# Two instruction queues of a split-precision MLP written in another order

## The chip, the cores and the metric

One core of a Trainium2 chip runs the kernel. The metric is the device time of one execution in microseconds (us). Before the change it is 2071.3 us, the median of three runs (2071.11 to 2071.33).

## The reference

The input is 32 sequences of 64 tokens with 512 features in float32. Four layers follow one another: two transformer-like blocks (L0, L2), each followed by an adapter (L1, L3). One block and one adapter, cut to what is computed:

```python
q, k, v = x @ Wq, x @ Wk, x @ Wv
attn = softmax(q @ k.T * V ** -0.5)
attn_out = (attn @ v) @ Wp + bp
cms_out = gelu(attn_out @ cW1 + cb1) @ cW2 + cb2 + one_hot(target_codes)
concat = concatenate([attn_out, cms_out], -1)                 # 1024 features
modifier = gelu(concat @ mW1 + mb1) @ mW2 + mb2               # hidden size 2048
x = clip(x + cms_out + modifier, 0.0, 1.0)

h = gelu(x @ W_down[role] + b_down[role])                     # adapter
x = layernorm(x + h @ W_up[role] + b_up[role]) * gamma[role] + beta[role]
```

## The kernel before

**Passes and units.** Each half of the batch (1024 tokens) goes through two block-and-adapter layers, so there are four passes `p`, each with the same sequence of work. The two MLPs of a block are cut into 16 units of 256 hidden features: units 0 to 7 are the first MLP, 8 to 15 the second (the "modifier"). The change lies in `second_unit`, which ScalarE and VectorE each run for the units 9 to 15. `fast(u)` is true for the units 9 to 14.

**Split precision.** Every matmul operand is held as a high part and a low part. ScalarE writes the high part (`ACT.Copy` into fp32r), VectorE writes the low part (`minus`, line 1408: operand minus high part), and a product is three matmuls (high-high, high-low, low-high). So for each weight block and each hidden activation there is a ScalarE instruction and then a VectorE instruction, and a matmul waits for the second.

**Strassen form.** In the units that are not `plain`, the first matrix of a unit is multiplied in seven products P1 to P7 (`terms`), and in the fast units the second one too (`fast_down`). The operands that are sums are made as follows:

- `combine` (GpSimd, lines 606, 608, 610, 613) makes the sums of weight blocks of the first matrix for unit u, `combine_down` (lines 622, 624, 625, 628) those of the second matrix. Line 606 may start when the weights of unit u have landed, line 610 when `weight_part(u, P5)` is done on VectorE, line 613 when `weight_part(u, P2)` is, and line 628 when `low_part(u, P5)` is.
- `weight_part(u, i)` splits a block of the first matrix, `split_part` (ScalarE) and `low_part` (VectorE) a block of the second.
- `hidden(u, H..)` applies Gelu on ScalarE and splits the result; `hidden_sum` (VectorE, line 1639) makes the sums of activations, `split_sum` (ScalarE) and `low_sum` (VectorE) split them.
- `make_z22` (line 1659) and `make_z12` (line 1664) finish two quadrants of the hidden layer from PSUM; Gelu H11 waits for the first and Gelu H01 for the second.
- `fast_add(u, i)` (VectorE, line 1653) adds a product of the second matrix from PSUM to `acc`; `add` (lines 1674, 1677) does so in the units that are not fast, and `add_x` (line 1690) adds the input tokens.

**Order of TensorE.** For a unit u whose predecessor is fast, `mlps` issues seven products of unit u and, between them, seven of unit u-1: `terms` P1, `fast_down` P5, `terms` P5, `fast_down` P3, `terms` P6, `fast_down` P1, `terms` P2, `fast_down` P6, `terms` P7, `fast_down` P7 and P2, `terms` P4, `fast_down` P4, `terms` P3. One of `terms` is 12 matmuls of 128x512, one of `fast_down` is 6. `fast_down(u-1, P3)` accumulates into the same PSUM banks as P5, and so waits until `fast_add(u-1, P5)` has read them; `fast_down(u-1, P1)` waits in the same way for `fast_add(u-1, P3)`, and `fast_down(u-1, P5)` for `low_sum(u-1, P5)`:

```python
pe.wait_ge(acc_done, {P5: a0 - (1 if fast(u - 1) else 2), P3: a0 + 1, P1: a0 + 2, P7: a0 + 3, P4: a0 + 4}[i])
```

**Order of the other engines.** Every engine executes its own queue in program order, written out by hand, and waits at each instruction for the semaphores of its inputs. Only these orders decide when an instruction runs. The SyncE queue loads the weights of unit u+1 (`w1m`) after VectorE's `weight_part(u, P3)`, and those of the second matrix (`w`) after the last `low_part` of the unit before.

Of the kernel before, what the change touches and what calls it, by code (L numbers as in the profile page):

```python
# [52 lines left out]
P1, P2, P3, P4, P5, P6, P7 = range(7)  # L53
MADE = (P1, P5, P2, P6, P7, P4, P3)
PLACE = {i: n for n, i in enumerate(MADE)}
H00, H11, H10, H01 = range(4)
# [25 lines left out]
def cond_seq_kernel(nc, x_in, fuse_in, c1_in, c2_in, m1_in, m2_in, down_in, up_in, roles_in, rows_in, bias_in, ids_in, out):  # L82
    with ExitStack() as ctx:
# [200 lines left out]
        def fast(u):  # L284
            return u in FAST
# [739 lines left out]
        def _(act):  # L1025
# [106 lines left out]
            def weight_part(p, u, i):  # L1132
                n, e = UNITS * p + u, strassen(p, u)
                if i in (P1, P6):
                    act.wait_ge(w1_loaded, 16 * (n + 1))
                if i in (P5, P6, P7, P3) and not plain(u):
                    act.wait_ge(w1_sums, 4 * e + {P5: 1, P7: 2, P6: 3, P3: 4}[i])
                if u == NG:
                    if i == P2:
                        act.wait_ge(prod[P1], e)  # L1140
                elif u == 1:
                    if i in PLAIN_ORDER:
                        act.wait_ge(quad_done, quads(p, 0, H01 if i in (P6, P7) else H11))
                elif u > NG:
                    place = turn(u, i)
                    if place < 0:
                        act.wait_ge(prod[P7], strassen(p, NG))
                    elif place < W1_SLOTS:
                        act.wait_ge(quad_done, quads(p, 1, H01 if place < 2 else H11))
                    else:  # L1150
                        row = place - W1_SLOTS + 2
                        act.wait_ge(prod[UP[row % 7]], strassen(p, NG + 1 + row // 7) + 1)
                elif u:
                    act.wait_ge(prod[i], e)
                elif p:
                    act.wait_ge(up_done, 8 * p)
                nc.scalar.activation(slot(u, i)[:, HI, :], w_source(u, i), ACT.Copy).then_inc(s_hi[i], 1)  # L1157
# [10 lines left out]
            def split_part(p, u, *which):  # L1168
                for i in which:
                    f, place = fasts(p, u), part_turn(u, i)  # L1170
                    if i in (P1, P2, P4):
                        act.wait_ge(w2_loaded, 16 * (UNITS * p + u + 1))
                    else:
                        act.wait_ge(w2_sums, 4 * f + {P5: 1, P6: 2, P7: 3, P3: 4}[i])
                    if place < W2_SLOTS:
                        act.wait_ge(prod[P5], strassen(p, NG + 1) + 1)
                    else:
                        row = place - W2_SLOTS
                        act.wait_ge(dn_done, dn_at(p, FAST[0] + row // 7) + row % 7 + 1)
                    nc.scalar.activation(part(u, i)[:, HI, :], part_source(i), ACT.Copy).then_inc(d_hi, 1)  # L1180

            def split_sum(p, u, *which):
                for i in which:
                    act.wait_ge(ht_made, 4 * fasts(p, u) + SUMS.index(i) + 1)
                    nc.scalar.activation(h_operand(i, HI), h_sum(i), ACT.Copy).then_inc(ht_hi, 1)
# [14 lines left out]
            def copy_p5(p, u):  # L1200
                act.wait_ge(prod[P5], strassen(p, u) + 1)
                act.wait_ge(h_hi[H11], UNITS * p + u)
                nc.scalar.activation(zt[:, 2, :], bank_c(u)[:, :], ACT.Copy).then_inc(p5_copied, 1)
# [90 lines left out]
            def second_unit(p, layer, u):  # L1294

                then = fast(u - 1)
                if then:
                    weight_part(p, u, P2)
                    hidden(p, layer, u - 1, H01)
                    copy_p1(p, u)  # L1300
                    split_sum(p, u - 1, P4)
                    split_part(p, u - 1, P2)
                    weight_part(p, u, P7)
                copy_p5(p, u)
                if then:
                    split_part(p, u - 1, P4)
                weight_part(p, u, P4)
                copy_u2(p, u)
                weight_part(p, u, P3)
                if then:  # L1310
                    copy_down(p, u - 1)
                hidden(p, layer, u, H00)
                if fast(u):
                    split_part(p, u, P5)
                    weight_part(p, u + 1, P1)
                    hidden(p, layer, u, H11)
                    split_part(p, u, P3)
                    weight_part(p, u + 1, P5)
                    split_part(p, u, P1, P6)
                    hidden(p, layer, u, H10)  # L1320
                    split_sum(p, u, P5)
                    weight_part(p, u + 1, P6)
                    split_sum(p, u, P7, P6)
                    split_part(p, u, P7)
                else:
                    adapter_part(p, 0)
                    hidden(p, layer, u, H11)
                    adapter_part(p, 1)
                    down_part(p, u)
                    hidden(p, layer, u, H10)  # L1330
                    up_part(p, 0)
                    hidden(p, layer, u, H01)

            for half in range(HALVES):
                for layer in range(LAYERS):
                    p = 2 * half + layer
# [69 lines left out]
        def _(dve):  # L1406
# [196 lines left out]
            def weight_part(p, u, i):  # L1603
                dve.wait_ge(s_hi[i], units(p, u, i) + 1)
                minus(slot(u, i)[:, LO, :], w_source(u, i), slot(u, i)[:, HI, :]).then_inc(s_lo[i], 1)
# [151 lines left out]
            def second_unit(p, layer, u):  # L1757

                then = fast(u - 1)
                if then:  # L1760
                    fast_add(p, u - 1, P5)
                    weight_part(p, u, P2)
                    hidden_sum(p, u - 1, P4)
                    low_part(p, u - 1, P7, P2)
                    low_sum(p, u - 1, P7)
                    fast_add(p, u - 1, P3)
                    low_part(p, u - 1, P4)
                    weight_part(p, u, P7)
                    hidden(p, u - 1, H01)
                    low_sum(p, u - 1, P6)  # L1770
                    weight_part(p, u, P4)
                    weight_part(p, u, P3)
                    low_sum(p, u - 1, P4)
                else:
                    weight_part(p, u, P4)
                    weight_part(p, u, P3)
                    add(p, layer, u - 1, 0, *range(KC))
                if fast(u):
                    if then:
                        fast_add(p, u - 1, P6)  # L1780
                        low_part(p, u, P5)
                        make_z22(p, u)
                        fast_add(p, u - 1, P7)
                        weight_part(p, u + 1, P1)
                        low_part(p, u, P3)
                    else:
                        low_part(p, u, P5)
                        make_z22(p, u)
                        weight_part(p, u + 1, P1)
                        low_part(p, u, P3)  # L1790
                        add(p, layer, u - 1, 1, *range(KC))
                    weight_part(p, u + 1, P5)
                    if then:
                        fast_add(p, u - 1, P2)
                    low_part(p, u, P1, P6)
                    hidden_sum(p, u, P5)
                    hidden_sum(p, u, P6)
                    hidden_sum(p, u, P7)
                    low_sum(p, u, P5)
                    if then:  # L1800
                        fast_add(p, u - 1, P4)
                    make_z12(p, u)
                    weight_part(p, u + 1, P6)
                    hidden(p, u, H00)
                    hidden(p, u, H11)
                    add_x(p, layer, u)
                else:
                    fast_add(p, u - 1, P6)
                    hidden(p, u, H00)
                    make_z22(p, u)  # L1810
                    fast_add(p, u - 1, P7)
                    adapter_part(p, 0)
                    fast_add(p, u - 1, P2)
                    adapter_part(p, 1)
                    hidden(p, u, H11)
                    down_part(p, u)
                    hidden(p, u, H10)
                    fast_add(p, u - 1, P4)
                    up_part(p, 0)
                    make_z12(p, u)  # L1820
                    hidden(p, u, H01)
                    add_x(p, layer, u)
# [154 lines left out]
```

## Time and profile before

| what | value |
|---|---|
| median of three runs | 2071.3 us |
| the profiled execution | 2071.11 us, span 2069.2 us |
| busy TensorE / VectorE / ScalarE / GpSimd | 2048.5 / 1513.9 / 1020.3 / 356.0 us |
| mean granted TensorE clock | 0.999 |
| first pass, unit 10 begins on TensorE | 331.44 us |
| first pass, unit 11 begins on TensorE | 362.68 us |

The span is the time from the first to the last instruction of the profiled execution; the execution's own time is 1.9 us longer. The busy time of an engine is the time in which it executed something other than waits, branches and the issue of transfers. In the rows of a timeline the first number is the start in us from the start of the span, the second the duration; a number in brackets at the end is the idle time of the engine just before, with what ended it. Instructions on one engine overlap a little: a VectorE instruction of 128x512 lasts 0.68 us, and the next one starts 0.60 us after it.

### The profile page before, as it was taken

Reading aid. Unit: us, or ns where it says so; the run is one execution under the profiler, and the core shown is the slowest. Engines: PE = TensorE matmul, PEld = TensorE weight load, DVE = VectorE, ACT = ScalarE, POOL = GpSimd, SP = SyncE. Lnnn points to the kernel's source line nnn. Section 1 sums busy time; section 2 is a strip of 40 time slices with the busy share of each in tenths; the row PEclk is TensorE's granted clock in tenths of the full one; section 3 lists DMA queues with packets and bytes.
Section 4 is the critical chain, followed back from the end, with each engine's and each line's share of the span. In section 5 each row is a group of like instructions: output and inputs, shape, how many; then the busy total and the mean of one; then the engine's idle time right before and its main releaser. Section 6 shows DMA issues by size and latency. Waiting matters only on the chain.

```text
span 2069.2 us, 27672 instructions
## 1 busy us (share of the span) xinstructions
PE 2048.5 (99%) x9500; PEld 1692.9 (82%) x9500; DVE 1513.9 (73%) x2353; ACT 1020.3 (49%) x1844; POOL 356.0 (17%) x378
## 2 busy tenths in 40 slices
PE   8999999999999999999999999999999999999998
PEld 7888887888788888788888888788888888878886
DVE  6576677888767666888877666788876766768877
ACT  5464454555356444555435544555534645445552
POOL 0011112321101102232000110223100111032211
PEclk9999999999999999999999999999999999999999
DMA  7411211212321121112460112022342011111143
GB/s 286 164 31 41 72 46 62 72 62 107 143 82 40 53 73 50 46 62 72 174 209 31 43 60 74 28 72 72 109 157 93 13 59 52 67 61 61 47 142 93
DMA packets 42377, 169.77 MB, mean 82 GB/s; under 512 B 5625, under 2 KB 9721, under 8 KB 34809
## 3 DMA queue, kind: packets, MB, share of 16 engines
q1 hardware_dynamic: 42096, 167.97, 23.4%
q8 instruction: 80, 1.31, 0.3%
q14 instruction: 57, 0.46, 0.1%
q10 hardware_dynamic: 144, 0.03, 0.0%
HBM read 146.97 MB, written 21.01 MB: 81 GB/s over the span
## 4 chain that ended last, share of the span: by engine, by line
PE 93%; DVE 4%; issue 1%; ACT 1%; DMA 0%; SPq 0%; DVEq 0%; ACTq 0%
PE psum L664 83%; PE psum L989 2%; PE psum L952 2%; PE psum L761 1%; PE psum L739 1%; PE psum L992 1%; PE psum L965 1%; DVE acc L1677 0%; DVE fpart L1408 0%; DVE acc L1674 0%; PE psum L977 0%; DVE wdp L1408 0%; PE psum L955 0%; PE psum L762 0%; PE psum L741 0%
## 5 line engine op out<-in xcount | busy, mean ns | idle before, releaser
L664 PE MATMUL psum<-hs,wd 128*128 128x512 f32 x1920 | 448.2, 390 | 0.5
L664 PEld LDWEIGHTS psum<-hs,wd 128*128 128x128 f32 x1920 | 360.2, 188 | 76.7 <-DVE acc L1677 2.2
L664 PE MATMUL psum<-cop,wsm 128*128 128x512 f32 x1416 | 354.8, 389 | 0.0
L664 PE MATMUL psum<-aop,wsm 128*128 128x512 f32 x1320 | 333.2, 390 | 0.0
L664 PE MATMUL psum<-aop,wsc 128*128 128x512 f32 x1320 | 311.4, 390 | 0.0
L664 PEld LDWEIGHTS psum<-cop,wsm 128*128 128x128 f32 x1416 | 265.9, 188 | 55.0
L664 PEld LDWEIGHTS psum<-aop,wsm 128*128 128x128 f32 x1320 | 247.9, 188 | 51.5
L664 PEld LDWEIGHTS psum<-aop,wsc 128*128 128x128 f32 x1320 | 247.6, 188 | 51.3
L1653 DVE TENSOR_TENSOR acc<-psum,acc 128x1024 f32<-128x1024 f32 x144 | 175.8, 1221 | 87.1 <-PE psum L664 86.9
L1677 DVE TENSOR_TENSOR acc<-psum,acc 128x512 f32<-128x512 f32 x256 | 167.6, 685 | 84.2 <-PE psum L664 84.1
L1408 DVE TENSOR_TENSOR hs<-hs_raw,hs 128x512 fp32r<-128x512 f32 x256 | 178.4, 705 | 43.5 <-ACT hs_raw L1229 43.4
L1228 ACT ACTIVATE hs<-psum,bias 128x512 fp32r<-128x512 f32 x120 | 82.1, 684 | 237.2 <-PE psum L664 237.2
L664 PE MATMUL psum<-hs,wdp 128*128 128x512 f32 x576 | 147.4, 392 | 7.7 <-issue 6.2
L1228 ACT ACTIVATE hs<-zt,bias 128x512 fp32r<-128x512 f32 x112 | 81.0, 724 | 128.8 <-PE psum L664 87.6
L664 PEld LDWEIGHTS psum<-hs,wdp 128*128 128x128 f32 x576 | 107.2, 188 | 34.0 <-issue 12.3
L1157 ACT ACTIVATE wsm<-w1m 128x512 fp32r<-128x512 f32 x156 | 96.1, 622 | 38.0 <-DMA w1m<-m_in 38.0
L1408 DVE TENSOR_TENSOR wsm<-w1m,wsm 128x512 fp32r<-128x512 f32 x156 | 110.7, 726 | 0.9 <-ACT wsm L1157 0.9
L664 PE MATMUL psum<-t,wdp 128*128 128x512 f32 x432 | 109.7, 390 | 0.0
L1659 DVE TENSOR_TENSOR zt<-psum,zt 128x512 f32<-128x512 f32 x56 | 38.7, 692 | 80.4 <-PE psum L664 80.4
L664 PEld LDWEIGHTS psum<-t,wdp 128*128 128x128 f32 x432 | 81.1, 188 | 16.8
L606 POOL TENSOR_TENSOR comb<-w1c 128x256 f32<-128x256 f32 x28 | 21.5, 767 | 420.7 <-DMA w1c<-c_in 420.7
L664 PE MATMUL psum<-fw,xs 128*128 128x512 f32 x384 | 93.1, 395 | 0.0
(191 smaller groups left out, 3027.2 us busy)
## 6 DMA issues: line engine op xcount, KB each, us to landing
w1m<-m_in SPq DMA_DIRECT2D x32, 1024.0 KB, 4.9
w1c<-c_in SPq DMA_DIRECT2D x32, 512.0 KB, 3.5
w<-c_in SPq DMA_DIRECT2D x32, 512.0 KB, 3.6
w<-m_in SPq DMA_DIRECT2D x32, 512.0 KB, 3.5
gains<-roles_in SPq DMA_DIRECT2D x30, 512.0 KB, 4.6
fw<-fused SPq DMA_DIRECT2D x6, 2048.0 KB, 10.2
fused<-fw SPq DMA_DIRECT2D x4, 2048.0 KB, 7.5
xmid<-x SPq DMA_DIRECT2D x4, 2048.0 KB, 6.6
```

Source lines behind the costliest of these rows:

```text
L606: nc.gpsimd.tensor_tensor(st, w_block(u, 1, 0), w_block(u, 1, 1), ALU.add).then_inc(w1_sums, 1)
L664: mm = nc.tensor.matmul(out, lhs(a), rhs(b), start=(start and n == 0), stop=(stop and n == total - 1), skip_group_check=reopened)
L739: nc.tensor.matmul(out, tq[:, j // 2, HI, j % 2, i * P:(i + 1) * P], xs[:, :, j, tile], start=(j == 0), stop=False)
L761: nc.tensor.matmul(out, val[:, HI, v_cols], val[:, :, p_cols], start=True, stop=False)
L952: nc.tensor.matmul(out, tokens, wdn_flat[:, bass.ds(role * (2 * KC * BN) + (c * KC + k) * BN, BN)], start=(b == 0 and k == 0 and a == c), ...
L989: nc.tensor.matmul(u_bank[i % 3][:, :], tokens, wup_flat[:, bass.ds(role * (4 * V) + (c * 2 + k) * V, V)], start=False, stop=False)
L1157: nc.scalar.activation(slot(u, i)[:, HI, :], w_source(u, i), ACT.Copy).then_inc(s_hi[i], 1)
L1228: nc.scalar.activation(hs[:, b, HI, m, :], h_source(h, u), ACT.Gelu, bias=b1)
L1408: return nc.vector.tensor_tensor(out, a, hi.bitcast(F32), ALU.subtract)
L1653: nc.vector.tensor_tensor(dst, bank, dst, ALU.add).then_inc(acc_done, 1)
L1659: nc.vector.tensor_tensor(zt[:, 2, :], bank_b()[:, :], zt[:, 2, :], ALU.add).then_inc(z22_done, 1)
L1677: nc.vector.tensor_tensor(dst, d_out[o][:, :], dst, ALU.add).then_inc(acc_done, 1)
```

## The change

The change rewrites the order of the calls in `second_unit` of ScalarE and of VectorE. No instruction is added or removed, no wait and no operand changes, and the orders of TensorE, GpSimd and SyncE stay. On ScalarE the split of P3 of the second matrix moves ahead, right behind that of P5, and `weight_part(u + 1, P6)` moves ahead of `split_sum(u, P5)`; `weight_part(u, P7)` and `weight_part(u, P4)` each go ahead of the split that preceded them, and `split_part(u, P7)` goes between two `split_sum`. On VectorE most calls move; `make_z12` and the low part of H00 go from the end of a unit into the next one.

```diff
@@ second_unit on ScalarE
                     copy_p1(p, u)
                     split_sum(p, u - 1, P4)
+                    weight_part(p, u, P7)
                     split_part(p, u - 1, P2)
-                    weight_part(p, u, P7)
                 copy_p5(p, u)
+                weight_part(p, u, P4)
                 if then:
                     split_part(p, u - 1, P4)
-                weight_part(p, u, P4)
                 copy_u2(p, u)
...
                 hidden(p, layer, u, H00)
                 if fast(u):
-                    split_part(p, u, P5)
+                    split_part(p, u, P5, P3)
                     weight_part(p, u + 1, P1)
                     hidden(p, layer, u, H11)
-                    split_part(p, u, P3)
                     weight_part(p, u + 1, P5)
                     split_part(p, u, P1, P6)
                     hidden(p, layer, u, H10)
+                    weight_part(p, u + 1, P6)
                     split_sum(p, u, P5)
-                    weight_part(p, u + 1, P6)
+                    split_part(p, u, P7)
                     split_sum(p, u, P7, P6)
-                    split_part(p, u, P7)
@@ second_unit on VectorE
                 then = fast(u - 1)
                 if then:
+                    make_z12(p, u - 1)
+                    weight_part(p, u, P2)
+                    hidden(p, u - 1, H00)
+                    low_sum(p, u - 1, P7)
+                    hidden_sum(p, u - 1, P4)
                     fast_add(p, u - 1, P5)
-                    weight_part(p, u, P2)
-                    hidden_sum(p, u - 1, P4)
-                    low_part(p, u - 1, P7, P2)
-                    low_sum(p, u - 1, P7)
-                    fast_add(p, u - 1, P3)
-                    low_part(p, u - 1, P4)
+                    low_sum(p, u - 1, P6)
                     weight_part(p, u, P7)
                     hidden(p, u - 1, H01)
-                    low_sum(p, u - 1, P6)
-                    weight_part(p, u, P4)
-                    weight_part(p, u, P3)
+                    low_part(p, u - 1, P2)
                     low_sum(p, u - 1, P4)
+                    fast_add(p, u - 1, P3)
+                weight_part(p, u, P4)
+                if then:
+                    low_part(p, u - 1, P4)
+                weight_part(p, u, P3)
+                if then:
+                    fast_add(p, u - 1, P6)
                 else:
-                    weight_part(p, u, P4)
-                    weight_part(p, u, P3)
                     add(p, layer, u - 1, 0, *range(KC))
                 if fast(u):
+                    low_part(p, u, P5, P3)
+                    make_z22(p, u)
+                    weight_part(p, u + 1, P1)
                     if then:
-                        fast_add(p, u - 1, P6)
-                        low_part(p, u, P5)
-                        make_z22(p, u)
                         fast_add(p, u - 1, P7)
-                        weight_part(p, u + 1, P1)
-                        low_part(p, u, P3)
+                        fast_add(p, u - 1, P2)
                     else:
-                        low_part(p, u, P5)
-                        make_z22(p, u)
-                        weight_part(p, u + 1, P1)
-                        low_part(p, u, P3)
                         add(p, layer, u - 1, 1, *range(KC))
                     weight_part(p, u + 1, P5)
-                    if then:
-                        fast_add(p, u - 1, P2)
                     low_part(p, u, P1, P6)
                     hidden_sum(p, u, P5)
                     hidden_sum(p, u, P6)
                     hidden_sum(p, u, P7)
+                    weight_part(p, u + 1, P6)
                     low_sum(p, u, P5)
+                    hidden(p, u, H11)
                     if then:
                         fast_add(p, u - 1, P4)
-                    make_z12(p, u)
-                    weight_part(p, u + 1, P6)
+                    add_x(p, layer, u)
+                    low_part(p, u, P7)
+                else:
                     hidden(p, u, H00)
-                    hidden(p, u, H11)
-                    add_x(p, layer, u)
-                else:
-                    fast_add(p, u - 1, P6)
-                    hidden(p, u, H00)
+                    adapter_part(p, 0)
                     make_z22(p, u)
                     fast_add(p, u - 1, P7)
-                    adapter_part(p, 0)
                     fast_add(p, u - 1, P2)
```

## Rows read from the trace of the kernel before

**Rows 1.** The page: busy time, share of the span, instructions

```profile
PE 2048.5 (99%) x9500; PEld 1692.9 (82%) x9500; DVE 1513.9 (73%) x2353; ACT 1020.3 (49%) x1844; POOL 356.0 (17%) x378
```

**Rows 2.** Stretches of the first pass: length, busy time by engine, then PEclk

```profile
334.00:345.00 11.00, 9.07 (x39) 6.74 (x38) 10.97 (x16) 7.53 (x15) 1.70 (x2) 1.00 0.00 0
345.00:506.00 161.00, 161.00 (x711) 133.37 (x712) 132.34 (x189) 87.48 (x158) 42.18 (x40) 1.00 0.25 86
```

**Rows 3.** Waits of TensorE: total us, times, longest us

```profile
PE psum L664 <- issue: 6.2, 4, 1.6
```

**Rows 4.** Timeline of TensorE, units 10 and 11

```profile
332.80 1.52 PE L664 MATMUL psum<-cop,wsm 128*128 128x512 f32 x6
335.88 1.63 PE L664 MATMUL psum<-hs,wdp 128*128 128x512 f32 x6 [1.55 <-issue]
...
340.19 1.61 PE L664 MATMUL psum<-hs,wdp 128*128 128x512 f32 x6
...
344.90 1.62 PE L664 MATMUL psum<-hs,wdp 128*128 128x512 f32 x6 [0.38 <-DVE acc L1653]
...
369.48 1.52 PE L664 MATMUL psum<-hs,wdp 128*128 128x512 f32 x6
```

**Rows 5.** Timeline of VectorE, from unit 9 into unit 10

```profile
332.98 1.59 DVE L1639 TENSOR_TENSOR zt<-hs_raw 128x512 f32<-128x512 f32 x1
...
335.10 0.68 DVE L1408 TENSOR_TENSOR hs<-hs_raw,hs 128x512 fp32r<-128x512 f32 x1
...
338.82 1.23 DVE L1653 TENSOR_TENSOR acc<-psum,acc 128x1024 f32<-128x1024 f32 x1
```

**Rows 6.** Timeline of VectorE, from unit 10 into unit 11

```profile
350.71 1.22 DVE L1653 TENSOR_TENSOR acc<-psum,acc 128x1024 f32<-128x1024 f32 x1 [2.02 <-PE psum L664]
...
353.36 0.69 DVE L1659 TENSOR_TENSOR zt<-psum,zt 128x512 f32<-128x512 f32 x1 [1.09 <-PE psum L664]
354.79 1.23 DVE L1653 TENSOR_TENSOR acc<-psum,acc 128x1024 f32<-128x1024 f32 x1 [0.74 <-PE psum L664]
...
359.53 0.69 DVE L1639 TENSOR_TENSOR hs_raw<-t_raw,hs_raw 128x512 f32<-128x512 f32 x1
...
367.03 1.22 DVE L1653 TENSOR_TENSOR acc<-psum,acc 128x1024 f32<-128x1024 f32 x1 [0.68 <-PE psum L664]
...
368.77 0.68 DVE L1639 TENSOR_TENSOR t_raw<-hs_raw,zt 128x512 f32<-128x512 f32 x1
369.37 1.52 DVE L1408 TENSOR_TENSOR wdp<-w,wdp 128x256 fp32r<-128x256 f32 x1
```

**Rows 7.** Timeline of GpSimd, units 9 to 11

```profile
331.68 2.34 POOL L610 TENSOR_TENSOR comb<-comb,w1m 128x512 f32<-128x512 f32 x1 [7.84 <-DVE wsm L1408]
...
352.35 0.74 POOL L628 TENSOR_TENSOR comb<-w,comb 128x256 f32<-128x256 f32 x1 [1.44 <-DVE wdp L1408]
353.12 1.30 POOL L606 TENSOR_TENSOR comb<-w1m 128x512 f32<-128x512 f32 x1
354.49 1.29 POOL L608 TENSOR_TENSOR w1m<-w1m 128x512 f32<-128x512 f32 x1
...
368.94 1.67 POOL L613 TENSOR_TENSOR w1m<-w1m,comb 128x512 f32<-128x512 f32 x1 [10.00 <-DVE wsm L1408]
```

**Rows 8.** Timeline of ScalarE, unit 10

```profile
350.44 0.42 ACT L1180 ACTIVATE wdp<-comb 128x256 fp32r<-128x256 f32 x1
...
358.80 0.69 ACT L1229 ACTIVATE t_raw<-psum,bias 128x512 f32<-128x512 f32 x1 [1.94 <-PE psum L664]
```

**Rows 9.** TensorE behind an idle stretch at the start

```profile
31.96 18.21 PE L664 MATMUL psum<-fpart 128*128 128x512 f32 x72 [2.93 <-DVE fw L1408]
```

**Rows 10.** The stretches behind it, columns as in rows 2

```profile
32.00:33.00 1.00, 1.00 (x4) 0.82 (x5) 1.00 (x3) 1.00 (x2) 0.00 (x0) 0.76 0.40 131
33.00:36.00 3.00, 3.00 (x9) 2.32 (x8) 3.00 (x4) 1.72 (x4) 0.00 (x0) 0.51 0.41 131
```

## The prediction

> **What bounds the kernel now.** I read the page first: TensorE is busy for 99% of the span [rows 1]. An order of the other engines' queues can then gain only where TensorE waits, and it loses as soon as an operand comes late. Next I read the stretches of one pass. Across units 9 to 15 TensorE is idle only in 334 to 345 us, the start of unit 10; from 345 to 506 us it is busy for all 161 us, with VectorE busy for 132.3 [rows 2]. The timeline of TensorE shows what is lost. The product that starts at 332.80 would end at 334.16 (six matmuls take 1.36, from the step of the rows), but `fast_down(9, P5)` starts at 335.88: 1.72 us. `fast_down(9, P3)` starts at 340.19 and `fast_down(9, P1)` at 344.90 [rows 4]. From 334.16 to 344.90 are 10.74 us, the work in it is 1.36 + 2.72 + 1.36 + 2.72 = 8.16, so unit 10 loses 2.58 us. The largest of them is there four times, once a pass [rows 3]. So 4 x 2.58 = 10.3 us (0.5%) is all there is to gain.
>
> From the timelines of VectorE, ScalarE and GpSimd I took the dates of one steady unit (10 into 11), since the pattern repeats every 28.56 us (7 x 2.72 + 7 x 1.36). Two facts matter. `fast_down(10, P3)` starts at 369.48 [rows 4] and needs `fast_add(10, P5)`, which ran from 367.03 to 368.25 [rows 6]. The release takes 0.14 to 0.15 us: 338.82 + 1.23 = 340.05, and TensorE went at 340.19 [rows 4, 5]. So the add must start by 369.48 - 0.15 - 1.22 = 368.11: slack 1.08 us.
>
> Second, VectorE and GpSimd hold each other up. Line 613 on GpSimd started at 368.94, while VectorE had just begun an instruction with both inputs in SBUF (368.77); it took 1.67 instead of 1.30, and VectorE's next one, a split of 128x256, took 1.52 instead of 0.41 [rows 6, 7]. It ended at 370.89, 0.28 us behind GpSimd's. The same shows at 332.98: 1.59 instead of 0.69, beside a line 610 of 2.34 [rows 5, 7]. But lines 606 and 608, at 353.12 and 354.49, lie beside `make_z22` (353.36) and a `fast_add` (354.79), which read one input from PSUM, and all four keep their usual length [rows 6, 7]. So an instruction with two SBUF inputs waits for a GpSimd instruction in progress, and one with a PSUM input does not.
>
> The Trainium skill says the same (SBUF — State Buffer, "Who interferes with whom"): an instruction of VectorE with two SBUF inputs contends with a GpSimd one that reads SBUF, one with at most one SBUF input does not. By it the orders before hide lines 606 and 608 under PSUM reads, and the new order takes that away; without the rule the sum below would be 2074.
>
> **The change part by part.** *Unit 9 into 10.* VectorE's `low_part(9, P3)` no longer sits behind Gelu H11, so the four `add` of unit 8 and `weight_part(10, P5)` come about 2.7 us earlier, and GpSimd's line 610 with them. I find `low_sum(9, P5)` done at about 333.8 where it was 335.78; TensorE needs it by 334.0, so the 1.72 us go. But `fast_add(9, P5)`, 338.82 before, now has ahead of it: H11, `add_x`, `low_part` P7, `make_z12`, `weight_part` P2, H00, `low_sum` P7 and `hidden_sum` P4. From 333.74 these take 7 x 0.60 + 0.33, plus about 1.1 for line 613 which starts behind `weight_part` P2 (as in [rows 6, 7]): it starts at 339.4 and `fast_down(9, P3)` at 340.75, 2.5 us later than the 338.24 that it could. `fast_down(9, P1)` then starts at 344.9, as before. Unit 10: net 0.
>
> *The steady units.* I keep TensorE at its dates of before and lay VectorE's new order along them. Steps are start to start: 0.60 for 128x512, 0.33 for 128x256, 1.14 for a `fast_add`.
>
> - `fast_add(9, P6)` 350.71 [rows 6] and `low_part(10, P5)` 351.85, as before; its high part is there (350.44 [rows 8]).
> - `low_part(10, P3)` is next and needs line 628, which waits for the instruction just named and ends at 353.09, and then ScalarE's split, 353.17 to 353.57. So VectorE comes to it at 353.61. Line 606 has started at 353.12 (as before [rows 7]; its weights land no later, since `weight_part(10, P3)`, which their load waits for, comes about 1 us earlier), ends at 354.42, and blocks it: it ends at 354.71 instead of 354.02.
> - `make_z22` 354.63 (353.36 before). The matmul that needs it starts at 355.88, so no stall. Gelu H11 is 1.3 us later, with no one waiting.
> - `weight_part(11, P1)` 355.23, blocked by line 608 (354.57 to 355.87): it ends at 356.42.
> - `fast_add` P7 356.34, P2 357.48, `weight_part(11, P5)` 358.62 (1.75 later than before).
> - `low_part` P1 and P6, `hidden_sum` P5 at 359.89; it was 359.53, set by Gelu H10 at 358.80 + 0.69 [rows 6, 8]. Line 610 falls here from 359.38 on. As in 331.68 to 334.02 it holds up a `hidden_sum`: P6 ends at 362.3 instead of 361.0.
> - `hidden_sum` P7 362.21, `weight_part` P6, `low_sum` P5, H11 (4 x 0.60), `fast_add(9, P4)` 364.61, `add_x` 365.93 (it waits for the add's end), `low_part` P7 366.53, `make_z12` 366.86, `weight_part(11, P2)` 367.46, H00 368.06.
> - `low_sum` P7 368.66 is blocked by line 613 (368.60 to 369.90) and ends at 370.45; `hidden_sum` P4 370.37; `fast_add(10, P5)` 370.97 to 372.19.
>
> `fast_down(10, P3)` starts at 372.34 instead of 369.48: 2.86 us, and 0.10 for the first matmul behind a wait (1.46 for six in unit 10, 1.36 later [rows 4]). That is 2.95. Nothing gives it back: the queue catches up while TensorE runs on, waits for `fast_add` P6 again, and the next unit repeats it. Of the four parts of the delay the order alone makes 0.46 (without any blocking the add would start at 368.57, against 368.11); lines 606, 608, 610 and 613 make the other 2.4.
>
> *The rest.* ScalarE's moves wait nowhere longer than VectorE (49% busy [rows 1]). SyncE's loads follow `weight_part(u, P3)` (earlier) and `low_part(u-1, P4)` (some 0.4 us later; their first use on ScalarE stays at 350.44 [rows 8], which Gelu H00 sets). In unit 15 `adapter_part(0)` goes ahead of `make_z22`; that ends 0.1 us from its date, cost 0 to 0.1. If that cover is gone, it costs up to the 1.14 us of one such instruction a pass.
>
> *Clock.* The one idle stretch of TensorE as long as these, 2.93 us, was followed by about 3.4 us at half clock, that is at 1.2 instead of 2.4 GHz [rows 9, 10]: lost 0.24 + 3 x 0.49 = 1.7 us. After the 1.72 us stall the clock stayed at 1.00 [rows 2]. The new stalls of 2.5 to 2.9 us lie nearer to the first. Bounds: none of the 24 stalls draws one (0) or all do (41 us). I take one in four, 10 us.
>
> **Sum.** Five units (11 to 15) x 2.95 = 14.8 us a pass, unit 10 net 0: 4 x 14.8 = 59. With the clock 69. The profiled execution took 2071.1, 0.2 below the median: 2140.
>
> **Rivals.**
>
> - *Blocked, but less.* If lines 606 and 608 miss VectorE's SBUF instructions (line 628 answering sooner, say), lines 610 and 613 remain: about 1.9 us a stall, 20 stalls less 1 to 2 us gained in each unit 10: 2071 + 38 - 6 = 2103. For it: dates within 0.5 us decide. Against: line 606 follows line 628 at once (352.35 + 0.74, 353.12 [rows 7]), and `low_part` P3 depends on line 628 too.
> - *No blocking at all.* The order alone: 20 x 0.56 = 11.2, less 4 x 2.0 in unit 10: 2074, no change that can be told. Against: [rows 5 to 7].
> - *Faster.* The point that decides is the start of `fast_add(u-1, P5)`. If it comes by 368.11 in the frame above, that is if the fourteen instructions from `hidden_sum` P5 on take 8.6 us instead of the 11.1 that I have, no stall is left and unit 10 gives all back: 2071 - 10 = 2061. For it: the 1.72 us stall is the largest there is, and the new order surely removes it. Against: even unblocked they are 0.46 us late.
> - *More clock.* Every second stall or more with half clock: 2150 to 2171.
>
> **How the numbers follow.** Chances: as summed, with few to half of the stalls drawing half clock, 0.52 (2120 to 2152); more clock 0.10; blocked less 0.20 (2080 to 2120); no blocking 0.07; faster 0.11. Likeliest 2140. The range leaves out faster and half of "no blocking": 2074 to 2168. The likeliest case's own range is 2120 to 2152. A measurement of this kernel tells apart about 0.2% (4 us). Faster 0.11, same 0.06, slower 0.83.
>
> **What would show it.** In the profile after: no idle of TensorE before `fast_down(9, P5)`; in each of units 10 to 15 an idle stretch of 2 to 3 us ended by VectorE's line 1653, before the first `fast_down` that follows 12 matmuls of `terms` P5; line 1408 instructions of 128x256 at 1 us and more beside line 606; longer lines 610 and 613. PEclk below 1.00 in 345 to 506 us would show the clock's part. I am wrong if VectorE reaches `fast_add` P5 in time, or if lines 606, 608 and 610 fall into its waits.

## The result and the profile after

The new order takes 2140.7 us (median of four runs, 2136.4 to 2142.9), where the order before takes 2071.3: the ratio is 1.0332, with a 95% interval of 1.0314 to 1.0350. The change costs 69 us.

The profiled execution of after took 2135.3 us (span 2133.4), 64.2 us over the profiled one of before. It is shorter than each of the four, so what follows compares it with the profiled execution of before only. The waits of TensorE say where most of that went. Columns: total us, times, longest us.

```profile
PE psum L664 <- DVE acc L1652: 55.9, 24, 3.1
...
PE psum L664 <- DVE zt L1658: 2.1, 3, 1.2
```

Line numbers behind the diff are one lower: 1652 is `fast_add`, 1658 `make_z22`, 1407 `minus`, 1638 `hidden_sum`. The wait at the start of unit 10 of [rows 3] is gone, and 24 new ones stand there, one for each of the units 10 to 15 in four passes. The first two on the timeline of TensorE:

```profile
338.19 1.62 PE L664 MATMUL psum<-hs,wdp 128*128 128x512 f32 x6 [1.24 <-DVE acc L1652]
...
369.26 1.62 PE L664 MATMUL psum<-hs,wdp 128*128 128x512 f32 x6 [2.22 <-DVE acc L1652]
```

Both are `fast_down` P3, behind 12 matmuls of `terms` P5. In the stretches of the first pass (columns as in [rows 2]) TensorE is busy for 149.9 of the 161 us that it filled before:

```profile
334.00:345.00 11.00, 9.76 (x44) 7.76 (x43) 9.55 (x15) 6.83 (x12) 2.86 (x1) 1.00 0.08 20
345.00:506.00 161.00, 149.91 (x658) 122.69 (x657) 126.75 (x172) 80.59 (x147) 44.70 (x40) 1.00 0.21 68
```

VectorE's first three rows lie at the start of unit 10; the others go from unit 10 into unit 11, the stretch of [rows 6]. Unit 10 begins on TensorE at 329.99 and unit 11 at 360.07, 1.45 and 2.61 us below the dates of before. The 1.45 us come from the start of the execution, where after has no stretch at half clock; the rest was gained in unit 10.

```profile
335.03 0.68 DVE L1407 TENSOR_TENSOR hs<-hs_raw,hs 128x512 fp32r<-128x512 f32 x1
335.63 0.68 DVE L1407 TENSOR_TENSOR t<-t_raw,t 128x512 fp32r<-128x512 f32 x1
336.23 0.68 DVE L1638 TENSOR_TENSOR t_raw<-hs_raw,zt 128x512 f32<-128x512 f32 x1
...
350.96 0.42 DVE L1407 TENSOR_TENSOR wdp<-comb,wdp 128x256 fp32r<-128x256 f32 x1 [1.30 <-ACT wdp L1180]
351.31 0.68 DVE L1658 TENSOR_TENSOR zt<-psum,zt 128x512 f32<-128x512 f32 x1
351.95 1.23 DVE L1407 TENSOR_TENSOR wsm<-w1m,wsm 128x512 fp32r<-128x512 f32 x1
...
356.30 1.51 DVE L1407 TENSOR_TENSOR wdp<-comb,wdp 128x256 fp32r<-128x256 f32 x1
357.73 0.68 DVE L1638 TENSOR_TENSOR hs_raw<-t_raw,hs_raw 128x512 f32<-128x512 f32 x1
...
365.00 0.68 DVE L1407 TENSOR_TENSOR hs<-hs_raw,hs 128x512 fp32r<-128x512 f32 x1
365.60 1.78 DVE L1407 TENSOR_TENSOR t<-t_raw,t 128x512 fp32r<-128x512 f32 x1
...
367.90 1.21 DVE L1652 TENSOR_TENSOR acc<-psum,acc 128x1024 f32<-128x1024 f32 x1
```

And GpSimd, which answers to [rows 7]:

```profile
335.19 2.86 POOL L613 TENSOR_TENSOR w1m<-w1m,comb 128x512 f32<-128x512 f32 x1 [6.30 <-DVE wsm L1407]
...
349.74 0.74 POOL L628 TENSOR_TENSOR comb<-w,comb 128x256 f32<-128x256 f32 x1 [1.05 <-DVE wdp L1407]
351.33 1.30 POOL L606 TENSOR_TENSOR comb<-w1m 128x512 f32<-128x512 f32 x1 [0.86 <-DMA w1m<-m_in]
352.71 1.64 POOL L608 TENSOR_TENSOR w1m<-w1m 128x512 f32<-128x512 f32 x1
356.12 1.41 POOL L610 TENSOR_TENSOR comb<-comb,w1m 128x512 f32<-128x512 f32 x1 [1.77 <-DVE wsm L1407]
365.16 1.67 POOL L613 TENSOR_TENSOR w1m<-w1m,comb 128x512 f32<-128x512 f32 x1 [7.63 <-DVE wsm L1407]
```

Three splits of VectorE are long, each beside a GpSimd sum: 1.23 instead of 0.68 (line 606), 1.51 instead of 0.41 (line 610), 1.78 instead of 0.68 (line 613). `fast_add(10, P5)` starts at 367.90, 7.83 us behind the start of unit 11; before it was 4.35 us (367.03 - 362.68).

The granted clock fell to half for one stretch of about 3.4 us seven times inside the four passes. One of them, columns as in [rows 10]:

```profile
884.00:888.00 4.00, 4.00 (x12) 3.13 (x11) 4.00 (x7) 1.04 (x3) 0.00 (x0) 0.57 0.00 0
```

It begins right behind a wait of 2.41 us and costs 4 x 0.43 = 1.7 us. Before had one such stretch, at its start [rows 10], and after has none there.

A wait costs more than the idle time that its row shows. From one `fast_down` P3 to the next there are 28.56 us of products; the 20 stretches from unit 10 to unit 15 last 31.35 us on average once 1.7 us are taken off for each stretch at half clock, so a steady unit loses 2.79 us. The row of its wait shows 2.55 on average. The difference, 0.24 us, is 0.10 for the first six matmuls behind the wait, and for the rest it is that the row of six matmuls ends 0.16 us later (1.52 us long) than the next six can start (1.36 from start to start).

So of the 64.2 us of the profiled execution: 24 waits for `fast_add`, 55.9 + 24 x 0.24 = 61.7; three for `make_z22`, 2.1 + 0.7 = 2.8; less the 4 x 2.68 = 10.7 us that before lost in its units 10 (362.68 - 331.44 - 28.56); that is 53.8. Half-clock stretches, seven against one, make 10.3. Together this is 64.1. The four runs of after differ by 6.6 us among themselves, and the mean granted clock of all five executions lies between 0.994 (2135.3 us) and 0.991 (2142.9 us).

### The profile page after: what moved, and what is told of

The parts are those of the page before. It is cut to its first block, busy times and chain, and to the rows that moved or that the text cites. A ratio compares the mean times of both kernels' runs of the same rounds, so it can differ in the third digit from the quotient of the medians.

```text
span 2133.4 us, 27672 instructions
## 1 busy us (share of the span) xinstructions
PE 2063.1 (97%) x9500; PEld 1698.7 (80%) x9500; DVE 1546.8 (73%) x2353; ACT 1025.5 (48%) x1844; POOL 362.6 (17%) x378
## 4 chain that ended last, share of the span: by engine, by line
PE 66%; DVE 18%; issue 8%; DMA 4%; POOL 2%; ACT 1%; SPq 0%; DVEq 0%; POOLq 0%; ACTq 0%
PE psum L664 57%; DVE wsm L1407 4%; DVE acc L1652 3%; DVE wdp L1407 3%; DMA w<-m_in 3%; DVE hs L1407 2%; PE psum L989 2%; PE psum L952 2%; PE psum L739 1%; PE psum L761 1%; DVE t_raw L1638 1%; DVE t L1407 1%; DVE zt L1638 1%; DVE zt L1663 1%; DVE hs_raw L1638 1%
## 5 line engine op out<-in xcount | busy, mean ns | idle before, releaser
L664 PE MATMUL psum<-aop,wsm 128*128 128x512 f32 x1320 | 340.7, 396 | 2.1 <-DVE zt L1658 2.1
L664 PEld LDWEIGHTS psum<-cop,wsm 128*128 128x128 f32 x1416 | 266.8, 188 | 55.9
L664 PEld LDWEIGHTS psum<-aop,wsm 128*128 128x128 f32 x1320 | 253.0, 192 | 56.9 <-issue 3.3
L664 PE MATMUL psum<-hs,wdp 128*128 128x512 f32 x576 | 152.3, 401 | 55.9 <-DVE acc L1652 55.9
L1407 DVE TENSOR_TENSOR wsm<-w1m,wsm 128x512 fp32r<-128x512 f32 x156 | 122.3, 788 | 32.8 <-ACT wsm L1157 32.7
L1407 DVE TENSOR_TENSOR wdp<-comb,wdp 128x256 fp32r<-128x256 f32 x72 | 66.5, 924 | 45.5 <-ACT wdp L1180 45.5
```

Of the source, the lines that this page charges most:

```text
L664: mm = nc.tensor.matmul(out, lhs(a), rhs(b), start=(start and n == 0), stop=(stop and n == total - 1), skip_group_check=reopened)
L1407: return nc.vector.tensor_tensor(out, a, hi.bitcast(F32), ALU.subtract)
```

## The experiments

All times are medians beside runs of the kernel before on the same chip, which gave 2071.4 to 2071.6 us. Added lines move the line numbers: in the runs with one fill `minus` is 1412 (1413 on the order before), `hidden_sum` 1643 and `fast_add` 1657, in the run with three fills `minus` is 1418 and `fast_add` 1663.

### GpSimd reads nothing

```diff
+            def fill_or_sum(u, out, left, right, op):
+                if kind_of(u):
+                    return nc.gpsimd.memset(out, 0.01)
+                return nc.gpsimd.tensor_tensor(out, left, right, op)
...
-                nc.gpsimd.tensor_tensor(st, w_block(u, 1, 0), w_block(u, 1, 1), ALU.add).then_inc(w1_sums, 1)
+                fill_or_sum(u, st, w_block(u, 1, 0), w_block(u, 1, 1), ALU.add).then_inc(w1_sums, 1)
```

The same for lines 608, 610 and 613, on the new order.

> The new order, but in units 9 to 15 GpSimd fills the four weight sums of the first matrix with a constant instead of computing them, so that it writes the same tiles and reads nothing from SBUF; the output is another. Blocking theory: VectorE's 1.0 to 1.8 us splits are back at 0.4 to 0.7, the add of P5 comes about 2 us earlier and the stalls of about 2.3 us shrink to 0.5 us or less; no half clock: 2069 to 2078 us. Rival, order alone (the queue is too long ahead of the add whatever GpSimd does): stalls stay at 2 us and more: 2125 to 2141 us.

Measured: 2078.2 us, ratio 1.0032 (1.0019 to 1.0045). The waits:

```profile
PE psum L669 <- DVE acc L1657: 8.0, 24, 0.4
```

Still 24 waits, but of 0.33 us instead of 2.33. On VectorE's timeline the splits have their usual length again, and from `hidden_sum` P5 to `fast_add` P5 it is 366.64 - 357.56 = 9.08 us:

```profile
357.56 0.69 DVE L1643 TENSOR_TENSOR hs_raw<-t_raw,hs_raw 128x512 f32<-128x512 f32 x1 [0.53 <-ACT t_raw L1234]
...
365.44 0.68 DVE L1412 TENSOR_TENSOR t<-t_raw,t 128x512 fp32r<-128x512 f32 x1
...
366.64 1.21 DVE L1657 TENSOR_TENSOR acc<-psum,acc 128x1024 f32<-128x1024 f32 x1
```

In the new order it was 367.90 - 357.73 = 10.17, and line 610 had already held VectorE up ahead of that. So the order alone gives this short wait, and what GpSimd does gives the rest. One fill lasts only 0.53 us, though, so this run does not tell reading from being busy. The next one does.

### GpSimd busy for longer, reading nothing

The helper of the run above, with two more fills ahead of the last one, each waiting for the one before:

```diff
                 if kind_of(u):
+                    for _ in range(2):
+                        fill_count[0] += 1
+                        nc.gpsimd.memset(out, 0.01).then_inc(fills, 1)
+                        pool.wait_ge(fills, fill_count[0])
                     return nc.gpsimd.memset(out, 0.01)
```

> The new order with each of GpSimd's four weight sums in units 9 to 15 replaced by three fills of the same tile, one after the other, so that GpSimd is busy for at least 1.6 us (the sums took 1.3 us) and reads nothing; the output is another. If it is the reading from SBUF that blocks VectorE's two-input instructions: stalls of 0.3 to 0.5 us as in the run with one fill, 2074 to 2082 us. If any busy GpSimd blocks them, reading or not: stalls of 1.5 us and more, 2115 us and more.

Measured: 2077.1 us, ratio 1.0027 (1.0015 to 1.0039). GpSimd where line 613 was, VectorE's `low_sum` P7 beside it, and TensorE's waits:

```profile
365.38 1.11 POOL L605 MEMSET w1m<- 128x512 f32 x2 [6.86 <-DVE wsm L1418]
366.55 0.53 POOL L607 MEMSET w1m<- 128x512 f32 x1
```

```profile
365.85 0.69 DVE L1418 TENSOR_TENSOR t<-t_raw,t 128x512 fp32r<-128x512 f32 x1
```

```profile
PE psum L675 <- DVE acc L1663: 8.0, 24, 0.4
```

GpSimd is busy for 1.7 us, and the split that took 1.78 us beside the sum takes its usual 0.69. So it is GpSimd's reading from SBUF that holds VectorE up, not its being busy. On VectorE's side the rows show which instructions are held up: those with two SBUF inputs are, and `make_z22` and `fast_add`, with one input from PSUM, are not [rows 6, 7]; no run changes that side.

The Trainium skill has it so (SBUF — State Buffer, "Who interferes with whom"): a VectorE instruction with two SBUF inputs contends with a GpSimd instruction that reads SBUF, not with one that only writes it. These runs agree with it: 0.33 us of wait with writes alone, 2.33 with reads.

### Which of the sums costs what

The same edit for line 613 alone, and then for 610 and 613.

> The new order with GpSimd's last sum alone (line 613, behind weight_part P2) as one fill; the output is another. It lengthened one split by 1.1 us, 2 to 6 us ahead of the add of P5, with nothing in between to hide it. Expected: the steady stalls of 2.2 us come down to 1.1 to 1.3, fewer half-clock stretches (0 to 2 instead of 7): 2092 to 2106 us. If the blocking works through its sum total only in part: 2110 us and more.

> The new order with lines 610 and 613 as fills; the output is another. Line 610 lengthened the split of P6 by 1.1 us, but VectorE would have waited for Gelu H10 for part of that time, so it is worth 0.7 to 0.9 us a stall. Expected: stalls of 0.3 to 0.6 us, no half clock: 2075 to 2086 us. If lines 606 and 608 still matter for the end of the unit: 2090 us and more.

Measured: 2106.8 us, ratio 1.0168 (1.0152 to 1.0183), for 613 alone; 2081.8 us, ratio 1.0049 (1.0033 to 1.0064), for both. Waits of TensorE in the first and in the second:

```profile
PE psum L669 <- DVE acc L1657: 35.0, 24, 2.1
...
PE psum L669 <- DVE zt L1663: 1.7, 3, 0.9
```

```profile
PE psum L669 <- DVE acc L1657: 13.0, 24, 1.5
...
PE psum L669 <- DVE zt L1663: 1.8, 3, 1.0
```

Per wait: 2.33 with all four sums, 1.46 without 613, 0.54 without 610 and 613, 0.33 without any. So, taken off in this order, line 613 is worth 0.9, 610 another 0.9, and 606 with 608 the remaining 0.2; what each would be worth alone was not run, and the trace of the new order shows line 606 worth more beside the others (the four sums, under the account of the prediction). The first run came out just above what was expected, with waits of 1.46 us where 1.1 to 1.3 stood; the clock gave part of its gain, with two half-clock stretches in the passes instead of seven.

### The add of P5 alone moved up

```diff
                     make_z12(p, u - 1)
+                    fast_add(p, u - 1, P5)
                     weight_part(p, u, P2)
                     hidden(p, u - 1, H00)
                     low_sum(p, u - 1, P7)
                     hidden_sum(p, u - 1, P4)
-                    fast_add(p, u - 1, P5)
```

> The new order with fast_add(u-1, P5) alone moved up, right behind make_z12. Theory of a debt (VectorE enters the unit about 2 us behind, and whatever sits last pays): the stall leaves fast_down P3 and comes back at fast_down P1, which waits for fast_add P3, with 1.5 to 2.2 us: 2105 to 2135 us. Rival (the place of this one add is the whole cause): no stall left: 2060 to 2068 us.

Measured: 2166.3 us, ratio 1.0458 (1.0440 to 1.0475), slower than the change itself. Waits, and the timeline of TensorE at unit 11:

```profile
PE psum L664 <- DVE acc L1652: 58.9, 24, 2.6
PE psum L664 <- issue: 8.3, 20, 0.4
```

```profile
369.72 1.63 PE L664 MATMUL psum<-hs,wdp 128*128 128x512 f32 x6 [0.41 <-issue]
...
376.65 1.77 PE L664 MATMUL psum<-hs,wdp 128*128 128x512 f32 x6 [2.56 <-DVE acc L1652]
```

The wait did not go, it moved to `fast_down` P1, the next product of the second matrix, where it waits for `fast_add` P3. A short one stays at P3, but no longer for the add: the low part of H00, which now stands behind the add and behind `weight_part` P2, ends at 368.94 + 0.68 = 369.62, and P3 starts at 369.72.

```profile
368.94 0.68 DVE L1407 TENSOR_TENSOR hs<-hs_raw,hs 128x512 fp32r<-128x512 f32 x1
```

The theory of a debt had the place right and the time too low: the waits are 67 us where I had 1.5 to 2.2 us each (2.56 measured), and here the clock fell to half 16 times in the passes, 27 us.

### Both adds moved up

```diff
                     make_z12(p, u - 1)
+                    fast_add(p, u - 1, P5)
+                    hidden(p, u - 1, H00)
                     weight_part(p, u, P2)
-                    hidden(p, u - 1, H00)
                     low_sum(p, u - 1, P7)
                     hidden_sum(p, u - 1, P4)
-                    fast_add(p, u - 1, P5)
+                    fast_add(p, u - 1, P3)
                     low_sum(p, u - 1, P6)
                     weight_part(p, u, P7)
                     hidden(p, u - 1, H01)
                     low_part(p, u - 1, P2)
                     low_sum(p, u - 1, P4)
-                    fast_add(p, u - 1, P3)
```

> The new order with fast_add P5 right behind make_z12 and fast_add P3 ahead of low_sum P6, weight_part P7, H01, low_part P2 and low_sum P4; H00 goes ahead of weight_part P2. Debt theory: work that TensorE wants late now pays and has the slack, so no stall of 2 us is left and the start of unit 10 keeps its gain of 2.6 us a pass; unit 15 still loses up to 1.2 us a pass at make_z22: 2061 to 2066 us. If blocking alone sets the stalls wherever the adds stand: 2110 us and more.

Measured: 2111.1 us, ratio 1.0188 (1.0171 to 1.0205). The time is that of the rival, but not for its reason, and the debt theory missed by 45 us: no wait for a `fast_add` is left, and another has come.

```profile
PE psum L664 <- DVE zt L1658: 31.4, 23, 2.9
```

The timelines of VectorE, then of GpSimd, in unit 11 show its cause:

```profile
376.24 0.41 DVE L1407 TENSOR_TENSOR wdp<-w,wdp 128x256 fp32r<-128x256 f32 x1
...
383.79 1.04 DVE L1407 TENSOR_TENSOR wdp<-comb,wdp 128x256 fp32r<-128x256 f32 x1 [1.77 <-ACT wdp L1180]
384.75 0.68 DVE L1658 TENSOR_TENSOR zt<-psum,zt 128x512 f32<-128x512 f32 x1
```

```profile
380.18 0.74 POOL L622 TENSOR_TENSOR comb<-w 128x256 f32<-128x256 f32 x1 [8.89 <-DMA w<-m_in]
...
382.57 0.73 POOL L628 TENSOR_TENSOR comb<-w,comb 128x256 f32<-128x256 f32 x1
383.26 1.28 POOL L606 TENSOR_TENSOR comb<-w1m 128x512 f32<-128x512 f32 x1
```

`low_part(10, P4)`, the last reader of the old weights, now runs at 376.24. Only then can the next weights be loaded, line 622 waits for them until 380.18, line 628 ends at 383.30, `low_part(11, P3)` waits for that and is then blocked by line 606, and `make_z22` stands behind it. The change had put `low_part` P3 ahead of `make_z22`. In the change as made no such wait is seen; as I read it, the wait at `fast_down` P3 covers it there. No run moves `make_z22` back to test this.

### ScalarE's order alone

ScalarE's `second_unit` of after, VectorE's of before.

> VectorE's order of before, ScalarE's order of after. If all of the loss is in VectorE's order: within 0.3% of before, 2066 to 2077 us (the split of P3 is earlier, that of P5's activation sum is later by up to 1 us at the start of unit 10). If ScalarE's order carries part of it: over 2080 us.

Measured: 2062.6 us, ratio 0.9954 (0.9937 to 0.9970): faster than before, below the range that was expected. TensorE no longer waits anywhere in the second MLP. So with ScalarE's new order in place, VectorE's new order costs the whole loss and 9 us more, and ScalarE's half of the change by itself is a gain. VectorE's new order beside ScalarE's old one was not run.

### One call moved, in unit 9

```diff
                 if fast(u):
                     split_part(p, u, P5)
+                    if not then:
+                        split_part(p, u, P3)
                     weight_part(p, u + 1, P1)
                     hidden(p, layer, u, H11)
-                    split_part(p, u, P3)
+                    if then:
+                        split_part(p, u, P3)
```

On the kernel before, ScalarE only.

> The kernel before with one call moved: in unit 9 alone ScalarE splits P3 of the second matrix ahead of Gelu H11. If the stalls at the start of unit 10 come from VectorE's queue standing behind this split for 5 us in unit 9: no wait of TensorE left in the second MLP, 2061 to 2064 us, like ScalarE's whole new order. If ScalarE's order helps in another place too: this one gains less than 4 us.

Measured: 2062.1 us, ratio 0.9954 (0.9940 to 0.9968). It is level with ScalarE's whole order, and these two beat both kernels by time. In the kernel before, VectorE stood idle for 5.25 us in front of this split; now it takes it 5.3 us earlier and goes on to the adds of unit 8. VectorE's row of before, and then of this kernel:

```profile
327.94 0.43 DVE L1408 TENSOR_TENSOR wdp<-comb,wdp 128x256 fp32r<-128x256 f32 x1 [5.25 <-ACT wdp L1180]
```

```profile
322.62 1.50 DVE L1411 TENSOR_TENSOR wdp<-comb,wdp 128x256 fp32r<-128x256 f32 x1
```

The span fell from 2069.2 to 2058.9, by 10.3 us. The start of unit 10, which answers to [rows 4]:

```profile
332.81 1.52 PE L664 MATMUL psum<-cop,wsm 128*128 128x512 f32 x6
334.17 1.52 PE L664 MATMUL psum<-hs,wdp 128*128 128x512 f32 x6
```

`fast_down(9, P5)` starts 1.36 us behind the product before it, without a gap.

### The order before with fills

The four fills on the kernel before.

> The kernel before with one fill for each of GpSimd's four sums in units 9 to 15; the output is another. The order of before has VectorE's PSUM reads beside lines 606 and 608 and slack behind 613, so only the 0.9 us by which line 610 lengthens a sum at the start of unit 10 comes back: 2066 to 2070 us. If blocking costs the order before as much as the new one: 2060 us and less, which the waits of TensorE there (2.6 us a pass) do not leave room for.

Measured: 2066.5 us, ratio 0.9975 (0.9966 to 0.9985). The wait at the start of unit 10 shrinks by 0.9 us a pass, from 6.2 to 2.6 us in total:

```profile
PE psum L669 <- issue: 2.6, 4, 0.7
```

The same edit gives 5 us here and 62 us in the new order. The order before ran beside GpSimd's sums at little cost.

## Why the prediction was right, and where its steps were off

- *Unit 9 into 10, `low_sum(9, P5)` in time:* right. The 1.55 us of idle are gone.
- *Unit 10, `fast_down` P3 late by 2.5 us, net 0:* too high. It starts 1.40 us later than it could (338.19 - 335.43 - 1.36). I let line 613 hold up one instruction, as in [rows 6, 7]; here GpSimd itself was held up (335.19, 2.86 us long) while VectorE ran three two-input instructions back to back. So unit 10 lost 1.50 us instead of the 2.68 of before, and gained 1.2 a pass instead of coming out even.
- *Units 11 to 15, 2.95 us each:* the mechanism was right, the size slightly high: 2.79 on average, with idle times of 2.13 to 3.12. The order's own part was right: the run with one fill has 29.15 us from one `fast_down` P3 to the next, 0.59 over 28.56, where I had 0.46 plus 0.10.
- *The four sums:* lines 610 and 613 block one instruction each, as predicted, but 610 blocked `low_part` P6 and not a `hidden_sum`. In the first pass line 606 did not fall on `low_part` P3. Counted from the start of unit 10, line 628 was done after 20.49 us where I had 21.65, so `low_part` P3 had passed when the weights for line 606 landed (21.34, where I had it start at 21.68). It fell on `weight_part` P1 instead. Over the whole run the two cases part cleanly. In nine of the 20 steady units `low_part` P3 keeps its 0.42 us, and the wait that follows is 2.13 to 2.41 us; in the other eleven it takes 1.05 us or more, as I had it, and the wait is 2.75 to 3.12. Line 606 on `low_part` P3 is thus worth 0.6 us, and the average of 2.79 is made of both.
- *Unit 15, `adapter_part(0)` ahead of `make_z22`, 0 to 0.1 us:* too low; 2.1 us in three of the four passes, within the bound of 1.14 a pass that I gave for lost cover, but for one of 1.23. In unit 15 of the third pass the adapter's split, waiting for ScalarE, ends at 1543.37 and `make_z22` starts at 1543.28, one step behind it.
- *Clock, one stall in four:* seven of 24 in the profiled execution, where I had six. That stalls of this length can draw half clock was read from [rows 9, 10]; the one in four was a choice between bounds of 0 and 41 us, and that it came so close is luck.
- *Sum:* 59 for waits and 10 for the clock, against 53.8 (20 x 2.79 = 55.8, less 4.7 in unit 10, plus 2.8 in unit 15) and 10.3 in the profiled execution. The median execution is 5.4 us longer than the profiled one, at a mean clock of 0.992 against 0.994, which two or three more half-clock stretches would give. So the waits were put about 5 us too high and the clock of the median about as much too low: that the total met 2140 to a microsecond is luck, and the mechanism and the range are what was right.
- *Rivals:* "no blocking at all", 2074, is near what the runs with fills show, 2077 to 2078. "Blocked, but less", 2103, is by its number near the run without line 613 (2106.8), but I had described it with lines 606 and 608 missing VectorE's SBUF instructions. For line 606 and `low_part` P3 that came true in nine of 20 units. The gain of 10.3 us in the "faster" rival was there to be had, and one call on ScalarE brought it.

Not tried: the clock at waits of a chosen length, and a new order of VectorE with PSUM reads laid beside lines 610 and 613.

## What to carry to other kernels

An engine that is busy for 80% of a stretch and meets every date has its slack in particular places. Before its queue is reordered, list for each instruction who waits for it and by when, and put what is wanted late behind it; moving the one instruction that a stall names only passes the stall to the next one in the queue, here from P3 to P1 and then to `make_z22`. With sums on GpSimd beside VectorE, the order before suggests laying VectorE's PSUM reads beside them, and not its instructions with two SBUF inputs: the sums cost that order 5 us and the new one 62. And look for the stall's origin far ahead of it: the 2.6 us at the start of unit 10 came from one ScalarE call in unit 9 behind which VectorE's queue had stood for 5 us.

## What the runs showed of the hardware

- Which engine is held up when VectorE and GpSimd both read SBUF is not settled by who starts first. Beside the same pattern of instructions line 613 took 2.86 us and blocked nothing (335.19), or took 1.67 and lengthened the next split by 1.1 us (365.16).
- The clock fell to half for about 3.4 us behind some idle stretches of TensorE and not behind others of the same length. In the four passes of the profiled executions it did so behind none of the waits of up to 1.74 us: not behind 24 of 0.33 us, nor behind the four of 1.55 us before. With a mean wait of 1.46 us (without line 613) and 1.37 us (both adds moved) it did so twice each, behind waits of 1.98, 2.06, 2.13 and 2.89 us. In the new order it did so seven times in 24, behind 2.16 us and not behind 3.12. With the add of P5 moved up it did so 15 times in the 20 units in which 2.56 us at P1 followed 0.41 us at P3 and 4.4 us of work, and once behind 1.86 us, the shortest. So two executions of one kernel can differ by it: those of the new order by 6.6 us, those of before by 1.0 to 3.2 in the four sets of runs, and those with the add of P5 moved up, though they have the most such stretches, by only 0.6.
